# Sharing a histogram between VectorE and ScalarE, and re-spacing the dense units of a graph network

## The edit

Five things are changed together.

1. Histogram: the splitting of `src` into columns moves ahead of the sort. The first 98 of 392 tiles go to ScalarE (a Sign over 785 columns, and Square then Relu for the high part), nine of them ahead of the sort; VectorE makes the other 294, with 785 columns and two operations in one instruction (is_lt, mult), and waits for its own last tile at every second one. What is counted is a running sum, so that differences of neighbouring columns give the histogram.
2. The edge networks (`mlp`) that ran between histogram tiles now run inside the sort, between its transposes, or ahead of the histogram.
3. Stage A has 157 units (59 of step 2 instead of 49), so the ticks have 78 units of step 2 instead of 98. The row groups of stage A start at tick 28 instead of 12, and nine stores of gathered `x` rows are spread over its first ticks (`XI_BEFORE` 40, before 47).
4. From the first unit of step 4 on, while slots run, only three of four ticks hold a dense unit; the rest of the units follow behind the slots. The slots' normalisation takes four ticks a pair instead of three.
5. In step 4 VectorE no longer adds `n` to the gated difference: TensorE sums both in PSUM with a third product with `center_pair`. `Rb` has four buffers.

```diff
+MLP_TURNS = (0, 2, 0, 2, 0, 2, 1, 2, 1, 2, 1, 2, 2, 3, 0, 5, 0, 5, 0, 6, 0, 5, 0, 0)
+HIST_EARLY = 9
+HIST_DVE = (TILES - HIST_EARLY) * 10 // 13
+HIST_ACT = TILES - HIST_DVE
...
-    units = [(2, j) for j in range(B_TILES) if j // 2 % 2 == 1]
+    units = [(2, j) for j in range(B_TILES) if j // 2 % 5 in (1, 3)]
     return units + [(3, j) for j in range(B_TILES)] + [(4, j) for j in range(B_TILES)]
...
+        UNIT_AT = [tick for tick in range(len(TICK)) if tick < NB or tick % 4 != 3]
+        UNIT_AT += range(len(TICK), len(TICK) + ND - len(UNIT_AT))
...
+            for d in range(HIST_DVE):
+                count_dve(d)
+                if counted - HIST_EARLY < (d + 1) * (HIST_ACT - HIST_EARLY) // HIST_DVE:
+                    count_act(counted)
+                    counted += 1
...
+            def signs(a):
+
+                if a >= 3:
+                    act.wait_ge(S["signs_used"], a - 2)
+                nc.scalar.activation(act_sq[a % 2], iota_hi, ACT.Square, bias=hi_f[:, a:a + 1], scale=-1.0).then_inc(S["hi_squared"], 1)
+                nc.scalar.activation(act_lo[a % 3], iota_lo, ACT.Sign, bias=lo_f[:, a:a + 1], scale=-1.0)
+                act.wait_ge(S["hi_squared"], a + 1)
+                nc.scalar.activation(act_hi[a % 3], act_sq[a % 2], ACT.Relu, bias=ones_f[:, 0:1], scale=-1.0).then_inc(S["signs_ready"], 1)
...
-                TS(one_hi[c % 4], iota_hi, hi_f[:, c:c + 1], None, ALU.is_equal)
-                TS(one_lo[c % NOL], iota_lo, lo_f[:, c:c + 1], None, ALU.is_equal).then_inc(S["ones_ready"], 1)
+            for d in range(HIST_DVE):
+                c = HIST_ACT + d
...
+                if d >= 1 and d % 2 == 0:
+                    dve.wait_ge(S["ones_ready"], d)
+                TS(one_hi[d % 4], iota_hi, hi_f[:, c:c + 1], None, ALU.is_equal)
+                TS(one_lo[d % NOL], iota_lo, lo_f[:, c:c + 1], 2.0, ALU.is_lt, ALU.mult).then_inc(S["ones_ready"], 1)
...
-                        nc.tensor.matmul(bank[7][:, cols], Db[m % 3][:, cols], center_pair[:, :], start=True, stop=False)
-                        mm = nc.tensor.matmul(bank[7][:, cols], xTb[m % 4][:, cols], center_pair[:, :], start=False, stop=True)
+                        nc.tensor.matmul(bank[7][:, cols], Rb[m % 4][:, cols], center_pair[:, :], start=True, stop=False)
+                        nc.tensor.matmul(bank[7][:, cols], xTb[m % 4][:, cols], center_pair[:, :], start=False, stop=False)
+                        mm = nc.tensor.matmul(bank[7][:, cols], Db[m % 3][:, cols], center_pair[:, :], start=False, stop=True)
...
-                if 2 <= tick < ND + 2:
-                    add_b(tick - 2)
+                if m2 is not None and m2 < NB:
+                    add_b(m2)
```

More of the change, by code:

```diff
@@ L48 @@
 LO = A_TILES * 8
+LO1 = LO + 1
 NEWTON_OPS = 10
@@ L57 @@
 NOL = 4
[L58 to L61, removed]
+ROW_AT = 28
+ROW_STEP = 41
+XI_BEFORE = 40
+XI_AT = 0
+XI_STEP = 42
 PAUSE = 8
 NORM_AT = 402
-def a_units():
-    units = [(1, 0), (1, 1), (1, 2), (2, 0)]
-    for j in range(4, A_TILES + 2, 2):
-        units += [(1, i) for i in (j - 1, j) if i < A_TILES] + [(2, j - 2)]
+MLP_FIRST = 5
+MLP_TURNS = (0, 2, 0, 2, 0, 2, 1, 2, 1, 2, 1, 2, 2, 3, 0, 5, 0, 5, 0, 6, 0, 5, 0, 0)
+HIST_EARLY = 9
+HIST_DVE = (TILES - HIST_EARLY) * 10 // 13
+HIST_ACT = TILES - HIST_DVE
+def a_units():
+    units, at, due, j = [], {}, [], 0
+    while j < A_TILES or due:
+        late = due and len(units) - at[due[0]] >= 3
+        if late and (units[-1][0] == 1 or len(units) - at[due[0]] >= 4 or j == A_TILES):
+            units.append((2, due.pop(0)))
+        elif j < A_TILES:
+            at[j] = len(units)
+            units.append((1, j))
+            if j % 5 not in (1, 3):
+                due.append(j)
+            j += 1
+        else:
+            units.append((2, due.pop(0)))
     return units
 def dense_units():
-    units = [(2, j) for j in range(B_TILES) if j // 2 % 2 == 1]
+    units = [(2, j) for j in range(B_TILES) if j // 2 % 5 in (1, 3)]
     return units + [(3, j) for j in range(B_TILES)] + [(4, j) for j in range(B_TILES)]
@@ L199, in gnn_program @@
         map_f = carve(LO)
[L200 to L203, removed]
         one_hi = [carve(P, BF16) for b in range(4)]
-        one_lo = [carve(LO, BF16) for b in range(NOL)]
+        one_lo = [carve(LO1, BF16) for b in range(NOL)]
         assert at[0] <= sort_end, (at[0], sort_end)
@@ L229, in gnn_program @@
         over = at[0]
+        at[0] = 3 * GW
+        iota_lo = carve(LO1, F16)
+        iota_hi = carve(P, F16)
+        hi_f = carve(TILES)
+        lo_f = carve(TILES)
+        sum_f = carve(LO1)
+        assert at[0] <= over, (at[0], over)
+        at[0] = over
         R = [carve(GW) for b in range(2)]
@@ L235, in gnn_program @@
         cnt_f = carve(LO)
-        acc_f = carve(LO)
+        acc_f = carve(LO1)
         node_f = carve(LO)
+        act_lo = [carve(LO1, BF16) for b in range(3)]
+        act_hi = [carve(P, BF16) for b in range(3)]
+        act_sq = [carve(P, BF16) for b in range(2)]
+        map_end = at[0]
+        at[0] -= 3 * ((LO1 + 1) // 2) + 3 * HID + P
         pos_i = carve(LO, I32)
         pos_a = carve(LO, I32)
+        at[0] = max(at[0], map_end)
         s8 = carve(A_TILES)
@@ L254, in gnn_program @@
         xTb = [carve(BW) for b in range(4)]
-        Rb = [carve(BW) for b in range(3)]
+        Rb = [carve(BW) for b in range(4)]
         Zb = [carve(BW) for b in range(3)]
@@ L324, in turn_list @@
                     k ^= 1
-            return res + [(kk[k], 0), (pp[p], 0)]
+            return res + [kk[k], pp[p]]
         TURNS = turn_list()
-        MLP_FIRST = 5
-        MLP_SORT = MLP_FIRST + sum(w for _, w in TURNS)
-        MLP_TILES = (TILES - 16) // (GROUPS + 1 - MLP_SORT)
+        assert len(TURNS) == len(MLP_TURNS)
+        LO_HALVES = ((0, LO // 2), (LO // 2, LO1 - LO // 2))
         ROW_TICK = {ROW_AT + ROW_STEP * g // 16: g for g in range(GROUPS)}
@@ L345, in gnn_program, with unit_at, units_to, norm_group_at @@
         AT = {k: tick for tick, k in enumerate(TICK) if k is not None}
+        UNIT_AT = [tick for tick in range(len(TICK)) if tick < NB or tick % 4 != 3]
+        UNIT_AT += range(len(TICK), len(TICK) + ND - len(UNIT_AT))
+        UNIT = {tick: m for m, tick in enumerate(UNIT_AT)}
+        def unit_at(tick):
+            return UNIT.get(tick)
+        def units_to(tick):
+            return sum(1 for at in UNIT_AT if at <= tick)
+        def norm_group_at(tick):
+            m = UNIT.get(tick)
+            return (m - NB) // 4 if m is not None and m >= NB and (m - NB) % 4 == 3 else None
         def slot_at(tick):
             return TICK[tick] if 0 <= tick < len(TICK) else None
-        DENSE_TICKS = ND + 12
-        TICKS = max(len(TICK) + 4, DENSE_TICKS, NORM_AT + 3 * PAIRS + 1)
+        DENSE_TICKS = UNIT_AT[-1] + 13
+        TICKS = max(len(TICK) + 4, DENSE_TICKS, NORM_AT + 4 * PAIRS + 1)
         def center_at(tick):
-            p, r = divmod(tick - NORM_AT, 3)
+            p, r = divmod(tick - NORM_AT, 4)
             g = 2 * p + r
@@ L451, in _ @@
                         load_x(j + 3)
-                if n >= XI_UNIT and xi_at < GROUPS:
+                if xi_at < GROUPS and n >= XI_AT + XI_STEP * (xi_at - XI_BEFORE) // 16:
                     store_xi(xi_at)
@@ L538, in _ @@
             load_mask(0)
-            for m in range(3):
-                load_dense(m)
+            for tick in range(3):
+                load_dense(unit_at(tick))
             for tick in range(TICKS):
@@ L548, in _ @@
                     load_mask(k // 2 + 1)
[L549 to L555, removed]
+                m = unit_at(tick + 3)
+                if m is not None:
+                    load_dense(m)
+                m = unit_at(tick - 4)
+                if m is not None and m < NB:
+                    store_dense(m)
+                q = norm_group_at(tick - 9)
+                if q is not None:
                     if q >= 1:
@@ L686, in mlp, with count_act, count_dve @@
                     mm.then_inc(S["base_summed"], 1)
+            def count_act(a):
+                pe.wait_ge(S["signs_ready"], a + 1)
+                for h, (at, cols) in enumerate(LO_HALVES):
+                    mm = nc.tensor.matmul(bank[6 + h][:, 0:cols], act_hi[a % 3], act_lo[a % 3][:, at:at + cols],
+                                          start=(a == 0), stop=(a == HIST_ACT - 1), skip_group_check=True)
+                mm.then_inc(S["signs_used"], 1)
+            def count_dve(d):
+                pe.wait_ge(S["ones_ready"], d + 1)
+                for h, (at, cols) in enumerate(LO_HALVES):
+                    mm = nc.tensor.matmul(bank[6 + h][:, 0:cols], one_hi[d % 4], one_lo[d % NOL][:, at:at + cols],
+                                          start=False, stop=False, skip_group_check=True)
+                mm.then_inc(S["ones_used"], 1)
+            done = counted = 0
+            while counted < HIST_EARLY:
+                count_act(counted)
```

(123 more changed lines are left out.)

80 lines of the change are left out of this document (35 added, 45 removed).

## What the kernel has to compute

```python
N, E, HID, N_STEPS = 100000, 50000, 64, 4
i, j = edge_index[0], edge_index[1]            # src, dst
msg_base = relu(edge_attr @ W1.T + b1) @ W2.T + b2
for _ in range(N_STEPS):
    msg = msg_base * h[j]
    agg = segment_sum(msg, i, num_segments=N)
    gi, gh = agg @ W_ih.T + b_ih, h @ W_hh.T + b_hh
    r = sigmoid(i_r + h_r)
    z = sigmoid(i_z + h_z)
    n = tanh(i_n + r * h_n)
    h = (1.0 - z) * n + z * h
x = layernorm(x + h)
```

## Baseline

| | us |
|---|---|
| time, median of 3 runs | 3803.61 (3796.07 to 3808.1) |
| profiled execution, own time | 3795.85 |
| profiled execution, span | 3794.1 |
| VectorE (DVE) busy | 3253.1 (86%) |
| TensorE (PE) busy | 3136.6 (83%) |
| GpSimd (POOL) busy | 2762.0 (73%) |
| ScalarE (ACT) busy | 2255.5 (59%) |

### One profiled run, no edit

How to read it: one execution, slowest core, us unless ns; L and a number is a source line. 1 busy time by engine, 2 the same in 40 slices (tenths; PEclk the granted TensorE clock), 3 DMA queues, 4 the chain that set the end, 5 groups by cost and what they waited for, 6 DMA issues and landing times. The chain is left out here.

```text
span 3794.1 us, 59515 instructions
## 1 busy us (share of the span) xinstructions
PE 3136.6 (83%) x15249; PEld 2229.6 (59%) x15249; DVE 3253.1 (86%) x8099; ACT 2255.5 (59%) x5539; POOL 2762.0 (73%) x2757
## 2 busy tenths in 40 slices
PE   5769969999979888888888888899899998766662
PEld 3432234444457777677777677777777777544552
DVE  7889957777779999889999899998899999998883
ACT  2210048888867666666666666666666666544452
POOL 7787767777757777577777577776676666777776
PEclk8679979999989999999999999999999999888886
DMA  6966668888856666566666566666555444333331
GB/s 97 127 82 74 78 146 244 239 239 243 238 140 162 150 154 154 145 148 153 153 151 151 139 152 152 151 158 151 140 135 133 133 132 131 104 117 115 112 109 54
DMA packets 714045, 548.80 MB, mean 145 GB/s; under 512 B 434422, under 2 KB 590673, under 8 KB 713711
## 3 DMA queue, kind: packets, MB, share of 16 engines
q1 hardware_dynamic: 625903, 444.35, 46.4%
q0 software_dynamic: 87808, 100.64, 13.7%
HBM read 328.56 MB, written 218.81 MB: 144 GB/s over the span
## 5 line engine op out<-in xcount | busy, mean ns | idle before, releaser
L593 POOL DMA_INDIRECT early<-table,src_row x1176 | 1177.0, 1001 | 499.0 <-issue 371.7
L803 PE MATMUL psum<-gate_w,early 128*128 128x256 f32 x3136 | 744.5, 380 | 0.0
L803 PEld LDWEIGHTS psum<-gate_w,early 128*128 128x128 f32 x3136 | 599.6, 191 | 119.6 <-issue 1.9
L820 PE MATMUL psum<-dense,gate_pair 128*128 128x256 f32 x1960 | 529.5, 393 | 168.4 <-ACT dense L966 168.4
L820 PEld LDWEIGHTS psum<-dense,gate_pair 128*128 128x128 f32 x1960 | 364.5, 193 | 257.4 <-ACT dense L966 209.8
L1357 DVE TENSOR_TENSOR_SCAN early<-early,psum 64x512 f32<-64x512 f32 x392 | 495.9, 1265 | 14.1 <-PE psum L790 12.4
L660 POOL DMA_INDIRECT out_dram<-msgb,rep_idx x392 | 413.9, 1056 | 127.6 <-issue 127.6
L593 POOL DMA_INDIRECT early<-xm,src_node x392 | 384.9, 982 | 147.3 <-issue 119.2
L593 POOL DMA_INDIRECT msgb<-x_dram,early x392 | 404.7, 1032 | 119.4 <-issue 119.4
L593 POOL DMA_INDIRECT early<-edge_rows,edge_idx x392 | 376.9, 961 | 132.3 <-issue 125.9
L827 PE MATMUL psum<-dense,gate_pair 128*128 128x256 f32 x980 | 334.8, 425 | 152.1 <-DVE dense L1400 150.1
(11 more groups left out here) (198 smaller groups left out, 6906.3 us busy)
## 6 DMA issues: line engine op xcount, KB each, us to landing
dense<-table SPq DMA_DIRECT2D x487, 128.0 KB
early<-run_mask SPq DMA_DIRECT2D x196, 256.0 KB
table<-early SPq DMA_DIRECT2D x147, 256.0 KB
early<-table SPq DMA_DIRECT2D x147, 256.0 KB
table<-dense SPq DMA_DIRECT2D x146, 256.0 KB, 4.0
table<-dense SPq DMA_DIRECT2D x292, 128.0 KB
xm<-dense SPq DMA_DIRECT2D x98, 260.0 KB, 4.5
early<-slot_x SPq DMA_DIRECT2D x98, 256.0 KB, 2.9
```

The lines of the kernel that those rows point to most:

```text
L593: pool.indirect_dma_start(out=o, out_offset=None, in_=rows, in_offset=bass.IndirectOffsetOnAxis(ap=idx, axis=0)).then_inc(s, 16)
L803: mm = nc.tensor.matmul(slot_gates[k % 2][:, u, :], X[k % 2][:, u * P:(u + 1) * P], gate_w[:, :], start=False, stop=(u == 3), skip_group_c ...
L820: mm = nc.tensor.matmul(bank[5][:, g * BW:(g + 1) * BW], gate_pair[:, g * P:(g + 1) * P], hTb[m % 3], start=True, stop=True)
```

## Measured

The kernel now needs 0.56% more time.

The changed kernel took 3823.3 us (median of 5 runs) against 3803.6 us before: a ratio of 1.0056, with a 95% interval of 1.0031 to 1.0081. It is slower by about 20 us; 3743 us, faster, was forecast.

A forecast was written before the change was run, and what follows sets the result against it. The prediction took GpSimd's in-order gathers and scatters to bound most of the kernel, with gains only where GpSimd waits. Gains of 10 us at stage A and 50 us in step 4 gave about 3743 us, between 3705 and 3785.

The forecast's parts named there:

- The histogram brings stage A forward by 40 to 55 us: Histogram: VectorE's 294 tiles need about 150 us, so stage A, starting about 519 us, should start 40 to 55 us earlier.
- Ten more units at 3.3 us take back 33 us: Stage A: ten more units at about 3.3 us each take back 33 us of its earlier start.
- GpSimd's row gathers also hold stage A, so 10 us of gain: Stage A: GpSimd gathers `x` until about 527 us, then 392 row tiles for about 500 us, leaving 10 us of gain.
- Steps 1 to 3 keep GpSimd's pace: Slots, steps 1 to 3: they keep going at the pace of GpSimd.
- Step 4 gains 50 us, until GpSimd binds: Slots, step 4: VectorE falls to about 4.7 us a tick from 5.7; GpSimd's 5.2 us then binds, gaining about 50 us.
- The dense work still ends just ahead of the scatter, no change: Tail: VectorE has 16 more units, each an addition shorter; dense work should still end just ahead of the scatter, no change.
- The way to the other side that was named: Histogram: VectorE's 785 columns run at half rate, delaying stage A some 80 us beyond today, ending near 3850 us; slower 0.07.

## Afterwards

### Why the prediction was wrong

The forecast was 3743 us, 60 us less than before; the measured time was 3823.3 us, 20 us more. The main cause of the slower time is the ten units of step 2 that were moved into stage A, with the order of units that came with them, ahead of everything that GpSimd still has to do. With a dense unit in every tick, 157 units up front took 3847.1 us and 147 units, with the row schedule that belongs to them, 3782.0 us on the same chip: 65 us. The row schedule alone, put back with 157 units, changed the time by 2.4 us. The spacing of the dense units, which was to give most of the gain, gave none that stands clear of noise. 147 units with the spacing were not run.

- **"The histogram brings stage A forward by 40 to 55 us": too high.** VectorE's 294 tiles took 190 us, not 150: 0.65 us a tile where 0.49 had been counted, since the pause at every second tile was counted as almost free. The histogram ended 30 us earlier, and stage A's first gate product came at 463 us instead of 493. The pause itself could not simply go: without it the histogram ended 35 us earlier and the kernel took 88 us more, since one gather of `x` took 142 us. The forecast also took an idle TensorE at 510 to 520 us for the time ahead of stage A, which it put at 519 us. Stage A had begun at 493 us and was stalled there; ScalarE's waits of the kernel before, 496 to 532 us:

```profile
ACT dense L892 <- DMA xm<-dense: 17.7, 1, 17.7
```

- **"Ten more units at 3.3 us take back 33 us": this step failed, and made the kernel slower.** At equal starts of stage A they delayed GpSimd's first gather of step 1 by 55 us. The unit's price was too low (3.8 us by the distances of gate products), and a new order came with the ten: at 20 places three units of step 1 stand in a row, and the distance behind the third is 5.7 us instead of 4.2. ScalarE waits in stage A for one of two `xm` buffers (17 waits, 16 us, against one wait of 0.5 us with 147 units); that these waits are the whole of the 1.5 us is not shown. And hardly anything was given back: with twenty units fewer in the ticks, step 4 and the scatter together were 5 us shorter, and steps 1 to 3 were 18 us longer.
- **"GpSimd's row gathers also hold stage A, so 10 us of gain": wrong.** GpSimd had 24 us of idle time ahead of step 1 even so. With its row gathers started 53 us earlier it waited between groups, and step 1 began 3 us earlier. In the measured pair of kernels step 1 began 8.6 us later, not 10 us earlier.
- **"Steps 1 to 3 keep GpSimd's pace": held.** From the first gather of step 1 to the first of step 4 it was 1603 us before and 1606 us after. With 157 units and a dense unit in every tick it was 1627 us, so this held together with the spacing.
- **"Step 4 gains 50 us, until GpSimd binds": the direction held, the size was half, and GpSimd did not come to bind.** Its gathers took 549.5 us instead of 577.2. VectorE did fall as forecast: 424 of 500 us, in which GpSimd issued 364 gathers, or 91 ticks, are 4.7 us a tick (before, 472 us for 347 gathers were 5.4 us a tick, not 5.7). But 390 gathers were possible in the 500 us, and GpSimd still waited 53 us for messages. Relieving VectorE alone was not enough: with TensorE's sum and a unit in every tick it fell from 472 to 447 of 500 us, and the gathers took 579 us, as before (577), while TensorE rose to 486. The gain came from the spacing, under which TensorE stayed at 447 of 500 us. With the third product taken back these gathers took 540 instead of 546 us. What held the messages that were still late is open.
- **"The dense work still ends just ahead of the scatter, no change": failed.** The scatter took 575 us instead of 541, with 46 us of new waits, nearly all for dense stores. By the program 90 units lay behind the slots instead of 74. With a unit in every tick and 157 units, which leaves 54 behind them, these waits were 0.3 us and the scatter took 537 us; with 147 units, which leaves 74, they were 0.6 us and it took 540 us. So the 16 units more behind the slots are the cause, or the slower normalisation of the slots that went with them; with the third product taken back the waits stayed at 47 us. Three of four ticks as a whole gave nothing clear of noise: 3845.9 us with it and 3847.1 us without. Work was moved out of a stage that GpSimd waits in and into one where it waits as well.
- **The way to the other side that was named did not come.** 785 columns took 448 ns in the changed kernel, against 428 ns for 784, not twice as much. The loss lay in where work was put.

The parts forecast as 10 and 50 us of gain and no change came out as 9 us lost, 28 us gained and 34 us lost, with 3 us lost in steps 1 to 3. So of the 80 us between forecast and measurement about 19 lie ahead of step 1 and 56 in step 4 and the scatter together, where 50 us of gain became 6 us of loss: for the sum, that was the largest miss.

What the change holds that is good shows once the ten units and the spacing are undone: with the shared histogram, the edge networks in the sort and TensorE's sum the kernel took 3782.0 us, 0.5% less than before (interval 0.3 to 0.7%), and step 1 began at 1047.5 us instead of 1066.6 (the trace of the kernel before is from the first chip). Only 5 us of these 19 come from the earlier first gate product (488 against 493 us); ScalarE's wait for the `xm` store at stage A's start was 4.0 us instead of 17.7, which is most of the rest. How much each of the three parts gave was not run.

### What to carry to other kernels

Work moved ahead of a serial queue (here GpSimd's gathers) delays all of it; it pays only if the place that it leaves was holding the queue, and here twenty units fewer in the ticks gave almost nothing back. When a stage is relieved by pushing work behind it, add up what the next stage must finish, and by when its consumer needs it, not only each engine's total. And price a reordered loop by the distances of its units in the trace, kind by kind: the new order waited 16 us in all at a double buffer where the old one waited 0.5 us, and its units stood further apart.

### What the runs showed of the hardware that was not expected

VectorE can hold one of GpSimd's gathers until VectorE's own next gap. Without the pause one gather took 142.22 us beside 285 pairs of tiles at 0.50 us, and ended within 0.1 us of the run's end at 426.07 us. In the kernel before, one took 18.50 us at 263 us, and ended at 281.57 us, where VectorE's first gap had opened at 281.45:

```profile
261.82 0.95 POOL L593 DMA_INDIRECT msgb<-x_dram,early  x1 [0.30 <-issue]
263.07 18.50 POOL L593 DMA_INDIRECT msgb<-x_dram,early  x1 [0.30 <-issue]
281.88 0.95 POOL L593 DMA_INDIRECT msgb<-x_dram,early  x1 [0.30 <-issue]
```

A run without a gap is not enough for it. From 282 to 470 us of the kernel before VectorE made the same kind of tiles in seven stretches of 21 us and one of 31 us without a gap, and the 16 to 24 gathers that began in each took 1.02 us at most. Both long gathers began while VectorE copied from PSUM between two of its tiles, in the kernel before as shown here, and without the pause from 283.63 to 284.36 us, where the gather began at 283.83:

```profile
262.87 0.54 DVE L1209 COPY dense<-psum 128x384 f32<-128x384 f32 x1
263.33 0.27 DVE L1210 COPY dense<-psum 8x128 f32<-8x128 f32 x1
```

Whether that is what tells the cases apart was not tried.

Waiting for its own last tile at every second one costs VectorE 0.13 us a tile (0.65 against 0.52 us over the whole histogram), and the gathers keep their 1.25 us beside it. The Trainium skill, "SBUF — State Buffer", section "Who interferes with whom", says that a VectorE instruction in a two-port mode and GpSimd share a pair of ports, which one of them holds for its whole instruction while the other is blocked. The section "SBUF: two separate sides" of the same page of the Trainium skill says that GpSimd cannot write the descriptors of its DMAs meanwhile. The trace agrees on the blocking at those two gathers, and shows there that it can outlast a single instruction by far: 142 us, where no instruction of VectorE took over 0.54 us. In the other eight stretches it shows no blocking, and in which mode the tiles ran no view shows.
